# Products of zeros in front of eight TensorE stages of the last two pieces

## What was changed

`FILL` names eight stages of pieces 2 and 3, and a number for each, 42 in all. When TensorE comes to such a stage in the list, it first waits for the bank of the stage to be free, then issues that many products of the tile of zeros with 512 columns into this bank, and then the stage as before. In `y0` and `fa0` the bank already holds values, so the products there add zeros to it (`start=False`) and no bank is waited for. The order of the stages and the banks stay as they were, and the other engines' programs too.

```diff
+FILL = {
+    ('o0', 3): 6,
+    ('mx', 2): 8,
+    ('y0', 3): 2,
+    ('fa0', 2): 7,
+    ('qt0', 3): 2,
+    ('tq7', 3): 4,
+    ('sl', 3): 6,
+    ('fa0', 3): 7,
+}
...
-        def run(stages):
+        def run(stages, before=None):
             for name, it in LISTED:
+                if before and (name, it) in FILL:
+                    before(name, it)
                 if name in stages:
                     stages[name](it)
...
+            def keep_busy(name, it):
+
+                adds = name[:2] in ("fa", "y0")
+                jobs = ["f0" if name[0] == "f" else name] if adds else BEGINS.get(name, [name])
+                if not adds:
+                    for job in jobs:
+                        begin(job, it)
+                for _ in range(FILL[name, it]):
+                    nc.tensor.matmul(ps(jobs[0], it)[:, :], zerob[:, :], zerob[:, :].unsqueeze(1).to_broadcast([P, NT, P]), start=not adds, stop=not adds)
...
-            run(stages)
+            run(stages, keep_busy)
```

## The computation

```python
h = silu(patches @ W1 + b1) @ W2 + b2
# attention: five mixed inputs, then a scan over 16 tokens
o_t = einsum('bhk,bhkv->bhv', r_t, S + bonus * kv);  S = exp(w_t) * S + kv
o = groupnorm(o) * ln_w + ln_b
h = layernorm(h + (o * g * sigmoid(g)) @ Wo.T)
# feed-forward: rows quantised to 8 bits, weights to -1, 0, 1
u = bit_linear(h, w1)                      # 256 -> 1024
u = silu(depthwise_conv1d(u, conv_w, conv_b))
h = layernorm(h + bit_linear(u, w2))       # 1024 -> 256
```

## The kernel as it stood

| | |
|---|---|
| median of 3 runs | 298.46 us (295.67 to 299.96) |
| the profiled execution, its time | 298.88 us |
| its span | 297.1 us |
| mean granted TensorE clock | 0.957 |
| PE busy | 269.2 us (91%) |
| DVE busy | 230.9 us (78%) |
| ACT busy | 178.5 us (60%) |
| POOL busy | 76.4 us (26%) |

### Profiler output for the unedited kernel

How to read it: one execution, slowest core, us unless ns; L and a number is a source line. 1 busy time by engine, 2 the same in 40 slices (tenths; PEclk the granted TensorE clock), 3 DMA queues, 4 the chain that set the end, 5 groups by cost and what they waited for, 6 DMA issues and landing times. The chain is left out here.

```text
span 297.1 us, 4161 instructions
## 1 busy us (share of the span) xinstructions
PE 269.2 (91%) x1337; PEld 152.5 (51%) x1337; DVE 230.9 (78%) x454; ACT 178.5 (60%) x281; POOL 76.4 (26%) x72
## 2 busy tenths in 40 slices
PE   7989999999999999999899999998897967899480
PEld 2433454475454684654356755753465735555250
DVE  0026789874759988999897989999899866689855
ACT  2021143343179899444789995655899652989541
POOL 1001950023840305027600502066202500000001
PEclk9999999999999999999999999999999598799956
DMA  7787015000000003300000000000010000000101
GB/s 204 271 300 324 2 14 198 0 3 0 0 3 0 0 2 106 107 2 0 2 36 35 2 0 1 0 3 0 1 73 1 2 0 0 0 3 0 71 0 72
DMA packets 5189, 13.68 MB, mean 46 GB/s; under 512 B 752, under 2 KB 2096, under 8 KB 4784
## 3 DMA queue, kind: packets, MB, share of 16 engines
q1 hardware_dynamic: 3872, 12.13, 11.7%
q10 hardware_dynamic: 1296, 1.29, 1.4%
HBM read 11.32 MB, written 2.10 MB: 45 GB/s over the span
## 5 line engine op out<-in xcount | busy, mean ns | idle before, releaser
L1225 POOL TENSOR_TENSOR mix<-mix,h 128x512 f32<-128x512 f32 x40 | 49.9, 1272 | 90.3 <-DVE mix L964 90.2
L391 PE MATMUL bank<-xT,tokw_sb 128*128 128x512 f32 x96 | 43.8, 598 | 0.8 <-DMA tokw_sb<-in_tokw 0.7
L378 PE MATMUL bank<-mix,attw_sb 128*128 128x512 f32 x64 | 31.7, 622 | 0.4 <-DVE mix L964 0.3
L1242 POOL TENSOR_TENSOR rs<-mv,cst 128x2 f32<-128x2 f32 x16 | 11.2, 700 | 81.0 <-DVE mv L1065 80.7
L964 DVE SCALAR_TENSOR_TENSOR mix<-bank,col,delta 128x512 f32<-128x512 f32 x40 | 28.3, 743 | 4.1 <-PE bank L378 2.9
L391 PEld LDWEIGHTS bank<-xT,tokw_sb 128*128 128x128 f32 x96 | 17.5, 190 | 22.9 <-issue 19.7
L1235 POOL TENSOR_TENSOR ostd<-ovar,cst 128x8 f32<-128x8 f32 x8 | 14.2, 1784 | 45.5 <-DVE ovar L1042 45.4
L1111 DVE SCALAR_TENSOR_TENSOR y<-bank,col,y 128x480 f32<-128x480 f32 x29 | 20.7, 712 | 2.8 <-ACT y L824 2.6
L824 ACT ACTIVATE y<-bank,col 128x512 f32<-128x512 f32 x29 | 22.1, 777 | 0.6 <-PE bank L588 0.6
L629 PE MATMUL bank<-w2q,y 128*128 128x256 f16 x120 | 18.7, 312 | 4.0 <-ACT y L865 3.9
L680 ACT ACTIVATE ut<-bank,inv 128x512 f32<-128x512 f32 x32 | 21.0, 691 | 1.3 <-PE bank L579 1.3
(11 more groups left out here) (148 smaller groups left out, 501.9 us busy)
## 6 DMA issues: line engine op xcount, KB each, us to landing
xT<-in_x SPq DMA_DIRECT2D x6, 768.0 KB, 4.3
y<-in_ffw SPq DMA_DIRECT2D x2, 1024.0 KB, 9.1
out_dram<-h SPq DMA_DIRECT2D x8, 256.0 KB, 2.0
xT<-in_x SPq DMA_DIRECT2D x6, 256.0 KB, 6.2
attw_sb<-in_attw SPq DMA_DIRECT2D x1, 1088.0 KB, 6.5
tokw_sb<-in_tokw ACTq DMA_DIRECT2D x6, 128.0 KB, 6.4
tokw_sb<-in_tokw ACTq DMA_DIRECT2D x1, 256.0 KB, 7.2
cst<-in_consts ACTq DMA_DIRECT2D x1, 210.0 KB, 7.1
```

Source lines behind the costliest of these rows:

```text
L378: last = nc.tensor.matmul(ps(name, it)[0:rows, 0:TILES[it] * P], lhs[t], rhs[t], start=(t == 0), stop=(t == n - 1))
L391: last = nc.tensor.matmul(ps(f"z{j}", it)[:, 0:c], tokw_sb[:, t, j * P:(j + 1) * P], xT[:, t, 0:c], start=(t == 0), stop=(t == KT - 1))
L1225: nc.gpsimd.tensor_tensor(mix[:, n, 0:c], mix[:, n, 0:c], h0s[it % 2][:, j, 0:c], ALU.add).then_inc(made(f"pm{name}{j}", it)[0], 1)
```

## Timing with the edit

The edit saved 1.0% of the run time.

| | before | with the change |
|---|---|---|
| median of 20 runs each, side by side | 297.78 us | 292.25 us |
| lowest to highest | 293.42 to 299.96 us | 291.98 to 294.39 us |
| the profiled execution: its time, its span | 298.88 us, 297.1 us | 292.13 us, 290.3 us |
| its mean granted TensorE clock | 0.957 | 0.992 |
| PE busy | 269.2 us | 270.2 us |

The ratio of the times is 0.9898, with a 95% interval of 0.9873 to 0.9923: faster by 1.0%, so within 2%. That ratio leaves out executions more than 1.5% above the quickest of their own kernel, which here takes out a part of what the change removes; the medians of all 20, 297.78 and 292.25 us, stand 1.9% apart.

A forecast was written before the change was run, and what follows sets the result against it. The kernel's end was taken as bound by a chain through all engines, its TensorE links at half clock. Terms of 1.0, 1.8, 0.9 and 2.1 us gave 5.8, taken as 5.0: 293.5 us, range 290.0 to 297.5.

The forecast's parts named there:

- the gate's products: Piece 3: g releases ScalarE late by 1.29 us, of which the prediction took 1.0 us as gain.
- the first output projection: It takes 3.65 us where the second output projection takes 1.89; predicted gain 1.8 us.
- the product behind the quantised rows: It takes 1.84 us for 4 products where 8 take 1.90; predicted gain 0.9 us.
- the last 24: Final products, taking 5.30 us; at full clock they would follow ScalarE's last planes and end about 2.1 us sooner.
- What was held back: Of 5.8 us only 5.0 taken: two gaps keep a rest and shortened TensorE work opens others, so one fall may partly remain.
- this comes back in each later stretch: After 226 us, clock falls to 0.50 recur where TensorE waits for VectorE or ScalarE, then has much to do.
- The way to slower: Clock falls anyway, 42 products take 19 us in gaps of 11 to 12, giving 305 us; over 2% slower: 0.06.

## Looking back

### Why the prediction was right

**The main cause.** The change takes falls of TensorE's clock from 2.4 to 1.2 GHz out of the end of the kernel; nothing else that it does was found to gain time. The numbers that show it: the kernel before, in a second traced execution whose clock happened to stay up until 275 us, had its stages within 0.04 us of those of the changed kernel, without one filling; with four falls its span was 297.1 us, with one 291.7 us, with the change and none while TensorE still had work 290.3 us. The early waits for the banks without the products left the kernel at 298.24 us, beside 298.02 us for the kernel before. The four falls stand in these windows of the first trace (the first number behind the last bracket is the clock):

```profile
232.00:234.00 2.00, 2.00 (x11) 2.00 (x11) 1.50 (x2) 0.71 (x3) 0.42 (x1) 0.50 0.04 8
...
244.00:246.00 2.00, 2.00 (x5) 1.64 (x6) 0.88 (x4) 0.00 (x0) 0.00 (x0) 0.50 0.00 0
...
254.00:256.00 2.00, 1.89 (x11) 1.20 (x9) 2.00 (x4) 1.99 (x5) 0.32 (x1) 0.56 0.00 0
...
284.00:286.00 2.00, 2.00 (x11) 1.43 (x10) 1.07 (x2) 2.00 (x3) 0.00 (x0) 0.50 0.00 0
```

**The sum.** The prediction took 1.0 us for the gate's products, 1.8 us for the first output projection, 0.9 us for the product behind the quantised rows and 2.1 us for the last 24, 5.8 us together. Start times of the same stages in the two profiled executions give what each was:

| stage starts | before | after | ahead by | gained since the line above |
|---|---|---|---|---|
| `o` of piece 3 | 228.23 | 227.91 | 0.32 | |
| first output projection | 243.96 | 241.38 | 2.58 | 2.26 |
| second output projection | 247.88 | 243.62 | 4.26 | 1.68 |
| the 8 products behind the quantised rows | 260.14 | 255.43 | 4.71 | 0.45 |
| the last 24 products | 282.75 | 278.04 | 4.71 | 0.00 |
| end of the span | 297.1 | 290.3 | 6.8 | 2.09 |

The second and the last term were right to 0.2 us. The first was mis-sized: 2.26 us, not 1.0. Only ScalarE's wait of 1.29 us for the gate's products was counted, but most of the stretch from `o` (scores times values, the first stage with a filling) up to the projection ran at half speed, and VectorE waited 2.10 us behind ScalarE where it waits 0.58 us after the change. Two rows of the first trace:

```profile
228.23 5.14 PE L518 MATMUL bank<-v,ax 128*128 128x64 f32 x32 [1.46 <-DVE ax L1037]
...
240.66 1.23 DVE L1124 TENSOR_TENSOR tops<-tops,xw 128x1024 f32<-128x1024 f32 x1 [2.10 <-ACT xw L856]
```

The same 32 products of `o` take 3.76 us after the change. The third term was 0.45 us, not 0.9. The slow products only made TensorE come late to the transposes of the next quantised rows: it started them at 259.00 us, 0.53 us after ScalarE had finished those rows (258.47 us), and after the change at 254.28 us, 0.06 us after them (254.22 us). The rest of the 0.9 us lay beside the work of VectorE and ScalarE on these rows. The 0.32 us were there before the first filling and are no part of the gain. The gain between these two executions is thus 6.5 us, against 5.8 us in the sum.

**The fillings fit.** The prediction said that a product costs 0.24 us at full clock and that the numbers fit their gaps. They do: 6 took 1.46 us and 7 took 1.67 us, and the stages behind them did not start later than with the gaps open and the clock up, but for one: the 8 products in front of the transposes for the largest value delayed these by 0.14 us (240.22 against 240.08 us), which the next wait took up (241.38 us in both). With twice the number the kernel took 295.68 us, 3.4 us more than with the change.

**What was held back.** The prediction kept 0.8 us back for a fall that would partly remain in the gaps' rests. In the traced execution none remained. What does remain, in five of 20 runs, is some 1.8 us (293.73 to 294.39 us, where the others have a median of 292.1) at a mean clock of 0.986. A traced execution with this mean clock, of the kernel with one product in each gap, had its fall at about 31.5 to 35 us, in a part that no filling touches. TensorE was busy there, so the prediction's reason, that a busy TensorE keeps the clock, does not always hold.

**What was not seen.** "Up to 226 us TensorE has the full clock" and "this comes back in each later stretch" were read from one execution as if they held for all. They don't: the unchanged kernel ran in 293.4 to 300.0 us, at mean clocks from 0.983 down to 0.951. The Trainium skill, page "TensorE: Matmul & The Clock Gate", section "What's actually happening", states that the window in which activity is judged runs freely and does not start with the kernel. The traces are in keeping with it: the same first gap, at the same time to a tenth of a microsecond, led to a fall in one execution and to none in another (without any filling `o` started at 227.89 us and took 5.48 us with the early waits alone, and at 227.91 us and 3.76 us in the second trace of the kernel before). That it is the place of such a window that decides, no run here shows. So the gain per run is a matter of which falls the run would have had: 6.8 us against the profiled execution, 1.4 us against the quick one, 5.5 us between the medians of 20.

**What was luck.** The predicted 293.5 us lay 1.25 us above the measured 292.25. The mechanism was right, but that the number came so near owes something to chance. The one profile at hand was of an execution of 298.88 us with four falls; from that of the 293.5 us execution, with one, the same way of adding up could have found the last term alone. The first term was 1.3 us too small and the third 0.45 us too large, and the three runs from which the 5.0 us were taken off had a median of 298.46 us, where 20 runs had 297.78.

**The way to slower.** It had the clock fall all the same and the fillings stick out by 7 us. No execution of the change was above 294.39 us, and in the traced one all 42 products ran at full clock and took 10.4 us by their rows, not 19.

**What stays open.** One product in each gap, 8 in place of 42, took 293.8 us in the median beside 296.36 us for the kernel before; the waits alone took 298.24 us beside 298.02. So it is the product, not the wait, that does it, and its runs follow the clock as the others do. Why so little in a gap lowers the number of falls so much was not shown. Nor does any run tell what each single filling is worth: with the last three alone the kernel took 295.69 us and with the first five alone 293.42 us, both beside 296.36 us, and the ratios to before were 0.9967 (0.9915 to 1.0019) and 0.9946 (0.9899 to 0.9993).

### What to carry to other kernels

Where a kernel's times scatter by a per cent or two, and its mean granted clock scatters with them, look for short waits of TensorE ahead of the stretches at half clock, and take more than one profile before pricing them: the quickest execution shows how much a steady clock can give at least. Here products of zeros that fit into the waits cost nothing that could be seen in the time and made the times both lower and narrower (a spread of 2.4 us instead of 6.5); what didn't fit cost time only where no later wait took it up. With executions that differ by 5 us, a ratio from a few runs is no evidence, not even for its sign: the unchanged kernel stood at 0.9855 to itself, from two runs of 293.52 us.

### What the runs showed of the hardware

- At the end of the kernel the clock fell to 1.2 GHz though no wait of TensorE there was longer than 2.22 us, and each had work on both sides. The Trainium skill, page "TensorE: Matmul & The Clock Gate", section "A second HAM failure mode: psum-queue depth-cycling", tells of a kernel in which TensorE idles briefly and often between groups of products and its clock goes up and down by it. The rows here are in keeping with that: 0.50 at 232, 244 and 284 us behind waits of 0.64 to 2.22 us.
- The early fall came while TensorE was busy. In the traced execution with one product in each gap it was busy 1.89 to 2.00 us of every 2 us from 18 us on, and the clock still fell at about 31.5 us; from 26.4 to 30.9 us its products read 32 partitions and not 128. In other executions of the same stages it didn't fall (28 to 38 us at 1.00). What brings it about was not tested.
